# Masked key blocks as constant rows, a narrower bias, one transpose for a group's maxima, and more buffers

## The chip, the cores and the metric

The program runs on one core of a Trainium2 chip. The metric is the device time of one execution in microseconds, the median of three runs. The profile is of one further execution; its span goes from the first to the last instruction.

## The reference

The input is `x` of 16 batches, 512 tokens, 128 channels. Each batch goes through two attentions and a mixture of experts:

```python
x = x + LN(attn0(LN(x)))     # 16 heads of 8, rotary q and k, + rel_bias_table[bucket(q - k)], causal
x = x + LN(ffn(LN(x)))       # ffn: u = h + attn1(LN1(h)) (16 heads of 8, causal, no bias, no rotary)
                             #      u + moe(LN2(u)): 8 experts of 128 -> 256 -> 128, top 2 of 8 per token
```

The relative bias is one constant per head from a distance of about 113 tokens on, so only keys near the query need a bias of their own; keys after the query are masked.

## The kernel before

**Scores.** Each attention (b, l), with l = 0 for the first and 1 for the second, has 8 pairs of heads in 4 groups of 2 pairs (4 heads). Query and key, split into three bf16 parts that are multiplied crosswise, lie as 48 rows (`ROWS` = 6 slots of 8) in `q_stack` and `k_stack`; one head of a pair (e = 0) in partitions 0 to 63, the other (e = 1) in 64 to 127. So the two matmuls of a pair use different halves of the array.

**Maxima.** `max_piece` computes scores with queries on the partitions, a tile of 128 queries by 128·(tile+1) keys (L1106). For l = 1 it adds a mask to the last 128 keys with two matmuls per head against halves of an identity (`eyes`), 128 and 64 columns wide (L1111). VectorE takes the maxima per query (L1631; for l = 0 with the bias added, L1637 and L1648). `split_max` on GpSimd splits a group's maxima into three bf16 parts (L1502 to L1505, 4 instructions). `turn_max` turns them into rows with 8 transposes of 128x6 (L1120), ScalarE copies 6x1024 to `m_rows` (L1340), and two DMAs on SyncE's queue put them as rows 48 to 50 into `q_stack` (L973).

**Probabilities.** `exp_piece` computes the scores again, keys on the partitions, with the three rows of maxima in the contraction (51 rows, `STACK`, L1136). For l = 0 it adds the bias with 6 matmuls per head and tile: three bf16 parts, each in two halves of 64 keys (L1144, widths 176 and 240, or 128 and 64 in the last tile). For l = 1 it adds the mask, 64 and 128 columns (L1150). ScalarE takes the exponential (L1356). `values` multiplies with v (L1168) into one bank, `ctxT` copies it out.

**Order.** A list of steps with due times (`every_step`) goes through a list scheduler (`in_time`) that uses estimated costs per step and engine (`parts_of`), dependences (`needs`), 7 PSUM banks and a small price for PE to change between wide and other work; it writes the order of each of the five in-order queues before the kernel is built. Attentions run in the order (0,0), (1,0), (0,1), (2,0), (1,1) and so on to (15,1). The maxima run three groups ahead of the exponentials, so while the exponentials of an l = 0 attention run, the maxima are mostly those of an l = 1 attention, and the other way round. The steps of the setup: band of the bias table to DRAM and back (`band_in`), `split_bias` on VectorE, `consts`, and 48 DMAs that clear `h_sorted` (`clear`, L1015).

**Experts.** Tokens of up to three batches are scattered to expert-sorted rows in DRAM (`scatter`, GpSimd indirect DMAs, L1519, from `normed[2]`, which is the buffer of `normed[0]`), read back in tiles of 128 (`fetch_h`), with the expert's weights of 384 KB per tile (`fetch_w`, L989 to L991, 3 buffers, `WBUF`). `up` (L1224, 8 matmul passes), tanh (L1390), `mul` on VectorE (L1772, L1777), `down` (L1233, 4 passes). 177 tiles in all; 7 sets, the last of one batch. `gather` (L1529) reads the results back.

## Time and profile before

| | us |
|---|---|
| median of 3 runs | 2315.74 (2309.4 to 2319.61) |
| the profiled execution's own time | 2318.61 |
| its span | 2316.8 |
| PE busy with matmuls | 1831.5 (79%) |
| VectorE busy | 1426.5 (62%) |
| ScalarE busy | 1146.6 (49%) |
| GpSimd busy | 1031.1 (45%) |
| DMA | 262.95 MB, 113 GB/s |
| mean granted TensorE clock | 0.898 of full speed |

Matmul ends are modelled and overlap their successors; the spacing of matmuls is read from the starts. A matmul row in the trace is one instruction; the two heads of a pair start 3 to 4 ns apart and run together, so below "a pair" is counted as one stream of columns.

### The profile page before, as it was taken

The numbers are of one execution on the slowest core, as the hardware profiler recorded it, in microseconds if no ns is written. First come the engines' busy times: TensorE is split into PE (matmuls) and PEld (weight loads), VectorE is DVE, ScalarE is ACT, GpSimd is POOL, SyncE is SP. The second block draws the span as 40 slices with busy tenths as digits, with TensorE's granted clock in tenths as the row PEclk, the third lists the DMA queues.
The fourth block names the chain that finished last, engine by engine and source line by source line (L and its number), as shares of the span: only waits on it lengthen the run. The fifth ranks groups of instructions, "written<-read, shape, count | busy, mean of one in ns | idle before, by whom it ended". The sixth has DMA issues, their size and how long they took to land.

```text
span 2316.8 us, 62832 instructions
## 1 busy us (share of the span) xinstructions
PE 1831.5 (79%) x23633; PEld 1190.0 (51%) x23633; DVE 1426.5 (62%) x4745; ACT 1146.6 (49%) x1721; POOL 1031.1 (45%) x1469
## 2 busy tenths in 40 slices
PE   1377898979788989888998979798888978868533
PEld 0245454546465656455565636465555646545433
DVE  1753767676758575757766675767676666446412
ACT  0155556556556565545564645555545554525111
POOL 3306335353535353453635364545535353546532
PEclk9589798989899999989898989899998989989767
DMA  9923333433354534445454435354444635374533
GB/s 165 272 63 75 84 71 75 84 70 72 98 114 114 118 94 106 103 111 129 112 129 114 107 100 132 103 127 107 114 120 106 151 96 131 103 177 134 152 115 93
DMA packets 209319, 262.95 MB, mean 113 GB/s; under 512 B 23259, under 2 KB 166780, under 8 KB 202876
## 3 DMA queue, kind: packets, MB, share of 16 engines
q1 hardware_dynamic: 197228, 240.12, 43.2%
q0 software_dynamic: 8192, 16.79, 2.6%
q8 instruction: 190, 3.11, 0.6%
q10 hardware_dynamic: 3600, 2.03, 0.3%
q14 instruction: 109, 0.89, 0.1%
HBM read 158.65 MB, written 98.63 MB: 111 GB/s over the span
## 4 chain that ended last, share of the span: by engine, by line
PE 37%; POOL 17%; DMA 13%; issue 12%; SPq 10%; DVE 6%; ACT 2%; ACTq 2%; POOLq 0%; DVEq 0%
PE single L1168 7%; PE banks L1144 7%; DMA h_sorted<-normed,rows_u 6%; DMA q_stack<-q_bounce 5%; PE banks L1224 4%; PE banks L1106 4%; PE banks L1136 4%; POOL y_rows L1529 3%; SPq L952 3%; POOL normed L1439 2%; PE banks L1233 2%; SPq L1015 2%; POOL h_sorted L1519 2%; POOL rstd L1435 2%; ACTq L1250 2%
## 5 line engine op out<-in xcount | busy, mean ns | idle before, releaser
L1356 ACT ACTIVATE probs<-banks 128x1024 f32<-128x1024 f32 (+2 forms) x768 | 665.2, 879 | 480.5 <-PE banks L1144 301.6
L1631 DVE TENSOR_REDUCE top<-banks 128x2 f32<-128x768 f32 (+3 forms) x384 | 395.7, 1044 | 201.2 <-PE banks L1111 199.2
L1168 PE MATMUL single<-probs,v_aug 128*32 128x512 f32 (+3 forms) x4096 | 392.5, 473 | 4.5 <-ACT probs L1356 4.2
L1136 PE MATMUL banks<-q_stack,k_stack 51*128 51x512 bf16 (+3 forms) x2048 | 316.4, 315 | 84.7 <-ACT probs L1356 37.0
L1106 PE MATMUL banks<-k_stack,q_stack 48*128 48x384 bf16 (+3 forms) x2048 | 301.3, 321 | 96.3 <-DMA q_stack<-q_bounce 45.3
L1144 PE MATMUL banks<-bias_kq,halves_bf 64*128 64x176 bf16 (+1 forms) x6144 | 304.4, 236 | 0.0
L1502 POOL CAST m_parts<-top 128x16 bf16<-128x16 f32 x128 | 27.3, 213 | 552.1 <-DVE top L1631 356.3
L1144 PEld LDWEIGHTS banks<-bias_kq,halves_bf 64*128 64x128 bf16 x6144 | 252.4, 96 | 34.5 <-issue 5.6
L1224 PE MATMUL banks<-hT_tile,wbuf 128*128 128x128 f32 x1416 | 218.3, 304 | 53.2 <-issue 45.7
L1224 PEld LDWEIGHTS banks<-hT_tile,wbuf 128*128 128x128 f32 x1416 | 189.8, 210 | 91.2 <-issue 68.9
L1648 DVE CUSTOM_DVE_ANT_0 near_sum<-banks,bias_qk,far_max 128x256 f32<-128x256 f32 x512 | 227.7, 482 | 9.0
L1519 POOL DMA_INDIRECT h_sorted<-normed,rows_u x128 | 130.1, 1016 | 209.9 <-DMA h_sorted<-normed,rows_u 159.3
L1637 DVE TENSOR_REDUCE far_max<-banks 128x2 f32<-128x256 f32 (+1 forms) x256 | 142.0, 555 | 121.3 <-PE banks L1106 120.0
L1136 PEld LDWEIGHTS banks<-q_stack,k_stack 51*128 51x128 bf16 x2048 | 102.1, 95 | 204.3 <-issue 80.8
L1106 PEld LDWEIGHTS banks<-k_stack,q_stack 48*128 48x128 bf16 x2048 | 96.3, 97 | 212.3 <-issue 108.9
L1340 ACT ACTIVATE m_rows<-banks 6x1024 bf16<-6x1024 bf16 x128 | 128.4, 1004 | 125.6 <-PE banks L1120 125.3
L1648 DVE CUSTOM_DVE_ANT_0 near_sum<-banks,bias_qk 128x128 f32<-128x128 f32 (+1 forms) x512 | 151.2, 354 | 61.7 <-PE banks L1106 60.3
L1529 POOL DMA_INDIRECT y_rows<-y_sorted,rows_y x128 | 124.6, 973 | 121.2 <-DMA y_sorted<-y_tiles 65.6
L1772 DVE SCALAR_TENSOR_TENSOR gated<-gated,banks 128x256 f32<-128x256 f32 x177 | 74.2, 419 | 165.6 <-ACT gated L1390 165.1
L1390 ACT ACTIVATE gated<-banks 128x256 f32<-128x256 f32 x177 | 67.7, 383 | 176.5 <-PE banks L1224 175.8
L1168 PEld LDWEIGHTS single<-probs,v_aug 128*32 128x32 f32 x4096 | 91.6, 111 | 98.5 <-issue 34.6
L1120 PE MATMUL banks<-eye_bf,m_parts 128*6 128x128 bf16 x1024 | 87.1, 235 | 65.5 <-POOLq L1506 58.2
(152 smaller groups left out, 3023.9 us busy)
## 6 DMA issues: line engine op xcount, KB each, us to landing
wbuf<-in_expert_weights SPq DMA_DIRECT2D x177, 384.0 KB, 3.4
k_stack<-k_bounce SPq DMA_DIRECT2D x64, 384.0 KB, 7.8
q_stack<-q_bounce SPq DMA_DIRECT2D x64, 384.0 KB, 9.2
k_bounce<-k_parts SPq DMA_DIRECT2D x64, 192.0 KB
q_bounce<-q_parts SPq DMA_DIRECT2D x64, 192.0 KB
h_sorted<-y_tiles SPq DMA_DIRECT2D x48, 256.0 KB, 3.8
h_tiles<-h_sorted SPq DMA_DIRECT2D x177, 64.0 KB, 2.1
y_sorted<-y_tiles SPq DMA_DIRECT2D x39, 256.0 KB, 3.9
```

The costliest lines, as they stand in the source:

```text
L1106: ins = mm(slot[:, e, keys * pr:keys * (pr + 1)], q_stack[p][rows(e, ROWS), pair, P * tile:P * tile + P], k_stack[p][rows(e, ROWS), pair, ...
L1136: ins = mm(slot[:, e, at:at + queries], k_stack[p][rows(e), pair, P * tile:P * tile + P], q_stack[p][rows(e), pair, P * tile:T], start=Tru ...
L1144: ins = mm(slot[:, e, at + first:at + last], eyes[rows(e, 64), a, :], bias_kq[rows(e, 64), part, a, pair, first:last], start=False, stop=( ...
L1168: ins = mm(single[32 * j:32 * j + 2 * VCOL, P * kt:T], v_flat[WHEN[b, l] % 2][:, at:at + 2 * VCOL], probs[:, prob_index(b, l, g, kt) % PBU ...
L1224: ins = mm(slot[:, 0, TILE * j:TILE * j + TILE], wbuf[:, i % WBUF, P * j:P * j + P], hT_tile[:, chunk % 2, TILE * (n % CHUNK):TILE * (n % ...
L1340: nc.scalar.activation(m_rows[:, g % 2, :], slot[:, 0, :].bitcast(BF16)[0:2 * MROWS, 0:GP * T], ACT.Copy).then_inc(m_copied, 1)
L1356: nc.scalar.activation(dst, src, ACT.Exp, scale=SCALE).then_inc(exp_done, 1)
L1519: nc.gpsimd.indirect_dma_start(h_sorted[k % 2].rearrange("i p c -> (i p) c"), bass.IndirectOffsetOnAxis(ap=rows_u[:, b % 2, i:i + 1], axis=0),
L1529: nc.gpsimd.indirect_dma_start(y_rows[:, i // NT, i % NT, :], None, y_sorted[SET_OF[b] % 2], bass.IndirectOffsetOnAxis(ap=rows_y[:, b, i:i ...
L1631: nc.vector.tensor_reduce(dst, scores, AX_X, ALU.max).then_inc(maxed[1], 1)
L1637: nc.vector.tensor_reduce(far_max[:, tile - 2, h0:h0 + count], scores[:, :, 0:keys - NEAR], AX_X, ALU.max).then_inc(far_maxed, 1)
L1648: nc.vector.tensor_tensor_reduce(out=near_sum[:, nears[0] % NBUF, 0:near], in0=slot[:, e, keys * (r + 1) - near:keys * (r + 1)], in1=bias_ ...
```

## The change

- **Blocks.** `q_stack` and `k_stack` get 12 constant rows (`BLOCKS` = 3·NT) between the 48 and the 3 of the maxima. A row is 1 on a block of later keys and -1e30 on the block of earlier queries, for 4 halves of 128 and 8 halves of 64 tokens, so whole masked blocks of 64x64 (and 32x32 within them) come out of the score matmul itself. `FIXED` is 60, `STACK` 63. The rows are written once at the start by a new step `blocks` of 8 DMAs from a constant, and the first maxima wait for them. What is left to add is a 64x64 triangle: the mask matmuls are 64 + 64 columns in both places instead of 128 + 64.
- **Bias.** The first two bf16 parts go together in one matmul (32 keys times two parts in 64 rows, `eye32`), in 4 pieces 144 columns wide (`WIDE32`), and the last part in 2 pieces 176 wide (`WIDE64`): still 6 matmuls per head and tile.
- **Maxima.** `m_parts` is laid out so that one transpose of 128x48 replaces the 8; ScalarE copies 48x128; the two DMAs write 24 pieces of 256 bytes each.
- **Buffers.** `WBUF` 3 to 5, `HBUF` 3 to 4, `PBUF` (probabilities) 3 to 4, a third `normed` buffer of its own, so that norm 0 of the next batch no longer waits for the scatters. `rank` takes one PSUM bank instead of two.
- **Planner.** The costs of `max`, `exp` and `turn_max` are lowered and `blocks` gets one.
- **Setup.** The bias is read back in six smaller DMAs (1.3 MB instead of 1.9 MB), and `split_bias` handles fewer elements. One load more on ScalarE's queue.

```diff
-STACK = ROWS + MROWS
+BLOCKS = 3 * NT
+FIXED = ROWS + BLOCKS
+STACK = FIXED + MROWS
-LOW, HIGH = 176, 240
+WIDE64, WIDE32 = 176, 144
-PBUF = 3
+PBUF = 4
-WBUF = 3
-HBUF = 3
+WBUF = 5
+HBUF = 4
+    steps.insert(steps.index(("consts",)) + 1, ("blocks",))
-        "turn_max": [("pe", 0.8, 0), ("act", 1.0, 0), ("sp", 1.4, 2.0)],
+        "turn_max": [("pe", 0.25, 0), ("act", 0.35, 0), ("sp", 1.4, 2.0)],
+        "blocks": [("sp", 4.0, 2.5)],
-        normed = [sb(f"normed{i}", [P, NT, C]) for i in range(2)]
-        normed.append(normed[0])
+        normed = [sb(f"normed{i}", [P, NT, C]) for i in range(3)]
+                def blocks(s):
+                    sp.wait_ge(consts_ready, 1)
+                    sp.wait_ge(stack_cleared, 1)
+                    for p in range(2):
+                        for e in range(2):
+                            for i, stack in enumerate((k_stack[p], q_stack[p])):
+                                sp.dma_start(stack[64 * e + ROWS:64 * e + FIXED, :, :],
+                                             blocks_bf[BLOCKS * i:BLOCKS * (i + 1), :].unsqueeze(1).broadcast_to(
+                                                 [BLOCKS, PAIRS, T])).then_inc(blocks_in, 16)
...
-                            for a, first in ((0, 0), (1, P // 2)):
+                            for a in range(2):
+                                last = keys * (pr + 1) - 64 * (1 - a)
                                 for e in range(2):
-                                    ins = mm(slot[:, e, keys * (pr + 1) - P + first:keys * (pr + 1)], eyes[rows(e, 64), a, :],
-                                             mask_qk[rows(e, 64), a, first:P], start=False, stop=(a == 1))
+                                    ins = mm(slot[:, e, last - 64:last], eye64(e, a), mask_qk[rows(e, 64), :], start=False, stop=(a == 1))
...
-                    for r in range(GP):
-                        for t in range(NT):
-                            ins = transpose(view[0:2 * MROWS, T * r + P * t:T * r + P * t + P],
-                                            m_parts[:, g % 2, t, 2 * MROWS * r:2 * MROWS * (r + 1)], eye_bf[:, :])
+                    ins = transpose(slot[:, 0, :].bitcast(BF16)[0:GH * MROWS * NT, 0:P],
+                                    m_parts[:, g % 2, :, :, :, :].rearrange("p e i r t -> p (e i r t)"), eye_bf[:, :])
...
-                            for part in range(3):
-                                for a in range(2):
-                                    first = P // 2 if a == 1 and part > 0 else 0
-                                    last = min((LOW, HIGH)[a], queries)
-                                    for e in range(2):
-                                        ins = mm(slot[:, e, at + first:at + last], eyes[rows(e, 64), a, :],
-                                                 bias_kq[rows(e, 64), part, a, pair, first:last], start=False,
-                                                 stop=(part == 2 and a == 1))
+                            for a in range(4):
+                                first, last = 32 * a, min(32 * a + WIDE32, queries)
+                                for e in range(2):
+                                    mm(slot[:, e, at + first:at + last], eye32(e, a), bias_two[rows(e, 64), pair, 0:last - first],
+                                       start=False, stop=False)
+                            for a in range(2):
+                                first, last = 64 * a, min(64 * a + WIDE64, queries)
+                                for e in range(2):
+                                    ins = mm(slot[:, e, at + first:at + last], eye64(e, a), bias_last[rows(e, 64), pair, 0:last - first],
+                                             start=False, stop=(a == 1))
                         else:
-                            for a, last in ((0, P // 2), (1, P)):
+                            for a in range(2):
                                 for e in range(2):
-                                    ins = mm(slot[:, e, at:at + last], eyes[rows(e, 64), a, :], mask_kq[rows(e, 64), a, 0:last],
-                                             start=False, stop=(a == 1))
+                                    ins = mm(slot[:, e, at + 64 * a:at + 64 * a + 64], eye64(e, a), mask_kq[rows(e, 64), :], start=False,
+                                             stop=(a == 1))
...
                 def norm(s, b, n):
                     if n == 0:
                         if b >= 1:
-                            pool.wait_ge(normed_turned, latest(s, ("to_channels", 0), ("to_channels", 2)))
-                        done = sum(t[0] == "scatter" for t in steps[:place[s]])
-                        if done:
-                            pool.wait_ge(scattered, 16 * done)
+                            pool.wait_ge(normed_turned, turn["to_channels", b - 1, 0])
                         apply(normed[0], x[b % 2], 0, 0).then_inc(normed_ready, 1)
```

## Rows read from the trace of the kernel before

**Rows 1.** Windows: us, busy us of each engine (instructions), granted clock, DMA share, GB/s.
```profile
126.00:248.00 122.00, 99.71 (x1518) 64.68 (x1520) 67.68 (x242) 62.06 (x80) 42.12 (x66) 0.89 0.36 76
245.00:2100.00 1855.00, 1593.41 (x21140) 1019.76 (x21137) 1235.48 (x4073) 1019.60 (x1506) 855.26 (x1255) 0.93 0.45 108
2100.00:2317.00 217.00, 108.68 (x849) 90.38 (x848) 74.67 (x276) 51.34 (x115) 90.48 (x103) 0.74 0.42 125
```
**Rows 2.** Windows: exponentials of l = 0, of l = 1, and a slow one of l = 1.
```profile
1250.10:1312.60 62.50, 56.03 (x863) 37.84 (x861) 36.31 (x81) 33.55 (x49) 28.11 (x46) 0.97 0.49 114
1312.60:1370.00 57.40, 47.73 (x565) 26.39 (x563) 47.05 (x200) 33.84 (x50) 29.16 (x40) 0.94 0.42 97
1699.90:1762.10 62.20, 48.20 (x557) 27.01 (x555) 43.83 (x176) 34.63 (x50) 38.12 (x52) 0.89 0.40 95
```
**Rows 3.** Groups by shape: count, busy us and mean ns, idle before, releaser.
```profile
L1144 PE MATMUL banks<-bias_kq,halves_bf 64*128 64x176 bf16 x3840 | 254.1, 241 | 0.0
L1144 PE MATMUL banks<-bias_kq,halves_bf 64*128 64x240 bf16 x768 | 104.4, 268 | 0.0
L1144 PE MATMUL banks<-bias_kq,halves_bf 64*128 64x128 bf16 x1024 | 48.6, 215 | 0.0
L1144 PE MATMUL banks<-bias_kq,halves_bf 64*128 64x64 bf16 x512 | 35.4, 189 | 0.0
L1111 PE MATMUL banks<-halves_bf 64*128 64x128 bf16 x1024 | 112.7, 226 | 0.0
L1111 PE MATMUL banks<-halves_bf 64*128 64x64 bf16 x1024 | 99.7, 194 | 0.0
L1150 PE MATMUL banks<-halves_bf 64*128 64x128 bf16 x1024 | 111.1, 223 | 0.0
L1150 PE MATMUL banks<-halves_bf 64*128 64x64 bf16 x1024 | 101.5, 199 | 0.7 <-issue 0.7
L1120 PE MATMUL banks<-eye_bf,m_parts 128*6 128x128 bf16 x1024 | 87.1, 235 | 65.5 <-POOLq L1506 58.2 <-issue 2.7 <-ACT probs L1356 1.5
```
**Rows 4.** Timeline of PE at 507 us: start us, us; the first row's form stands for all twelve.
```profile
507.15 0.65 PE L1144 MATMUL banks<-bias_kq,halves_bf 64*128 64x176 bf16 x12
507.63 0.28 PE L1106 MATMUL banks<-k_stack,q_stack 48*128 48x256 bf16 x2
```
**Rows 5.** Timeline of PE at 505 us, the last tile of an l = 1 piece.
```profile
505.42 0.22 PE L1136 MATMUL banks<-q_stack,k_stack 51*128 51x128 bf16 x2
505.48 0.25 PE L1150 MATMUL banks<-halves_bf 64*128 64x64 bf16 x4
505.57 0.22 PE L1136 MATMUL banks<-q_stack,k_stack 51*128 51x128 bf16 x2
```
**Rows 6.** Timeline of PE: the transposes of a group's maxima.
```profile
509.33 0.61 PE L1120 MATMUL banks<-eye_bf,m_parts 128*6 128x128 bf16 x8 [0.30 <-POOLq L1506]
```
**Rows 7.** Timeline of PE at 363 us: 8 columns against 128x128 weights.
```profile
363.02 0.29 PE L1206 MATMUL banks<-taken,counting 128*128 128x8 bf16 x6
363.18 0.24 PE L1209 MATMUL banks<-taken,counting 128*128 128x8 bf16 x4
```
**Rows 8.** Waits, whole trace: us in total, times, longest us.
```profile
PE banks L1120 <- POOLq L1506: 58.2, 23, 9.2
PE banks L1106 <- DMA q_stack<-q_bounce: 45.3, 11, 7.6
POOL normed L1439 <- DMA h_sorted<-normed,rows_u: 23.2, 9, 9.4
PE banks L1136 <- DMA q_stack<-m_rows: 20.8, 2, 19.3
```
**Rows 9.** Waits of PE in 2170 to 2300 us.
```profile
PE banks L1216 <- DMA h_tiles<-h_sorted: 27.0, 2, 26.5
PE banks L1224 <- issue: 24.2, 17, 5.3
```
**Rows 10.** Groups: the copy of the turned maxima, and a 128x128 copy.
```profile
L1340 ACT ACTIVATE m_rows<-banks 6x1024 bf16<-6x1024 bf16 x128 | 128.4, 1004 | 125.6 <-PE banks L1120 125.3
L1400 ACT ACTIVATE y_tiles<-banks 128x128 f32<-128x128 f32 x177 | 48.4, 273 | 51.8 <-PE banks L1233 49.3
```
**Rows 11.** Timeline of SyncE's queue in the setup; DMA issues: KB each, us to landing.
```profile
74.89 39.81 SPq L1015 DMA_DIRECT2D h_sorted<-y_tiles x38
...
h_tiles<-h_sorted SPq DMA_DIRECT2D x177, 64.0 KB, 2.1
```

More of the change, by code:

```diff
@@ L255, in parts_of @@
         tile, _, pairs = MAX_PIECES[i]
-        pe = pairs * (0.11 + 0.05 * tile + 0.09 * l) + 0.05
+        pe = pairs * (0.11 + 0.05 * tile + 0.06 * l) + 0.05
         dve = (0.29, 0.48, 0.69, 0.82)[tile] * 2 * pairs if l == 0 else (0.7, 1.22, 0.95, 1.22)[tile]
@@ L261, in parts_of @@
         tile, _, pairs = EXP_PIECES[i]
-        pe = pairs * (0.11 + 0.035 * (3 - tile) + (0.45 if tile < 3 else 0.3) * (l == 0) + 0.09 * l) + 0.05
+        pe = pairs * (0.11 + 0.035 * (3 - tile) + (0.39 if tile < 3 else 0.22) * (l == 0) + 0.06 * l) + 0.05
         return [("pe", pe, 0), ("act", (1.02, 0.81, 1.02, 0.6)[tile], 0)]
@@ L382, in needs @@
         out.append((("project_q", 0, 0), "dve"))
+    elif kind == "blocks":
+        out.append((("consts",), "dve"))
     elif kind == "to_channels":
@@ L472, in needs @@
         out.append((("stats", b, 2 if n == 3 else n), "pool"))
-        if n in (0, 4):
-            for k in (("to_channels", 0), ("to_channels", 2)):
-                if latest(step, *k):
-                    out.append((latest(step, *k), "pe"))
-            if latest(step, "scatter"):
-                out.append((latest(step, "scatter"), "pool"))
+        if n in (0, 4) and b >= 1:
+            out.append((("to_channels", b - 1, (0, 2)[n == 4]), "pe"))
+        if n == 4 and b >= 1:
+            out.append((("scatter", b - 1, 2 * NT - 1), "pool"))
         if n == 1:
@@ L657, in shape_constants @@
     bucket = np.where(n < 0, BUCKETS, bucket)
-    assert (bucket[n >= LOW - P // 2 + 1] == BUCKETS - 1).all() and HIGH == LOW + P // 2
+    assert (bucket[n >= WIDE64 - P // 2 + 1] == BUCKETS - 1).all() and WIDE64 - WIDE32 == P // 4
     forward = (np.arange(BUCKETS + 1)[:, None] == bucket[None, :])
     eye = np.eye(P)
-    causal = np.where(np.arange(P)[:, None] > np.arange(P)[None, :], MASKED, 0.0)
-    two = lambda x: np.concatenate([np.tile(x[:P // 2], (2, 1)), np.tile(x[P // 2:], (2, 1))], axis=1)
+    triangle = np.where(np.arange(P // 2)[:, None] > np.arange(P // 2)[None, :], MASKED, 0.0)
+    wide64, wide32 = np.zeros((P // 2, 3 * P // 2)), np.zeros((P // 2, 7 * P // 4))
+    wide64[:, P // 2:P] = np.eye(P // 2)
+    wide32[:, 3 * P // 4:P] = np.tile(np.eye(P // 4), (2, 1))
+    pieces = np.tile(np.concatenate([wide64, wide32, triangle, triangle.T], axis=1), (2, 1))
+    at = np.arange(T)
+    later = [(at // P == t) & (at % P >= P // 2) for t in range(NT)]
+    earlier = [(at // P == t) & (at % P < P // 2) for t in range(NT)]
+    later += [(at // (P // 2) == t) & (at % (P // 2) >= P // 4) for t in range(2 * NT)]
+    earlier += [(at // (P // 2) == t) & (at % (P // 2) < P // 4) for t in range(2 * NT)]
+    blocks = np.concatenate([np.array(later) * 1.0, np.array(earlier) * MASKED])
     ids = np.tile(np.arange(EXPERTS), NT)
@@ L672, in shape_constants @@
         "eye": f(eye),
-        "halves": f(np.stack([two(causal), two(causal.T), two(eye)], axis=1)),
+        "pieces": f(pieces), "blocks": f(blocks),
         "counting": f(np.stack([np.triu(np.ones((P, P)), 1), np.ones((P, P))], axis=1)),
@@ L709, in sandwich @@
         eye_bf = sb("eye_bf", [P, P], BF16)
-        halves_bf = sb("halves_bf", [P, 3, 2, P], BF16)
-        mask_kq, mask_qk, eyes = (halves_bf[:, i, :, :] for i in range(3))
+        sizes = [3 * P // 2, 7 * P // 4, P // 2, P // 2]
+        PIECE_COLS = sum(sizes)
+        pieces_bf = sb("pieces_bf", [P, PIECE_COLS], BF16)
+        wide64, wide32, mask_kq, mask_qk = (pieces_bf[:, sum(sizes[:i]):sum(sizes[:i + 1])] for i in range(4))
         counting = sb("counting", [P, 2, P], BF16)
@@ L1554, in split_bias @@
                 def split_bias(s):
-                    dve.wait_ge(half_read, 64)
-                    n = 0
-                    for half in range(2):
-                        whole = bias_half[half]
-                        for part in range(3):
-                            nc.vector.tensor_copy(bias_kq[:, part, half, :, :], whole).then_inc(bias_split, 1)
-                            n += 1
-                            if part < 2:
-                                dve.wait_ge(bias_split, n)
-                                step(nc.vector.tensor_tensor(whole, whole, bias_kq[:, part, half, :, :], ALU.subtract))
+                    dve.wait_ge(part_read, 16 * 6)
+                    step(nc.vector.tensor_copy(bias_two[:, :, :], whole32))
+                    step(nc.vector.tensor_tensor(whole32, whole32, bias_two[:, :, :], ALU.subtract))
+                    for e in range(2):
+                        second = slice(64 * e + 32, 64 * e + 64)
+                        ins = nc.vector.tensor_copy(bias_two[second, :, :], whole32[second, :, :])
+                    ins.then_inc(bias_split, 1)
+                    for part in range(2):
+                        step(nc.vector.tensor_copy(bias_last[:, :, :], whole64))
+                        step(nc.vector.tensor_tensor(whole64, whole64, bias_last[:, :, :], ALU.subtract))
+                    nc.vector.tensor_copy(bias_last[:, :, :], whole64).then_inc(bias_split, 1)
                 def stats(s, b, n):
```

75 lines of the change are left out of this document (42 added, 33 removed).

## The prediction

> **What bounds the kernel now.** I read the windows of the whole run first. From 245 to 2100 us the kernel is in its steady state, and there TensorE is busy 1593 of 1855 us (86%), VectorE 67%, the others less [rows 1]. Before it lies a setup of about 126 us and behind it a drain of 217 us in which TensorE is busy half the time. I then cut the steady state where the exponentials change from one kind of attention to the other [rows 2]. While the exponentials of an l = 0 attention run (and the maxima of an l = 1), TensorE is busy 56.0 of 62.5 us, 90%: TensorE sets the pace, VectorE has 36 us. While those of an l = 1 attention run, TensorE is busy 47.7 of 57.4 us and VectorE 47.1: two engines are equally loaded and neither is full. So a microsecond taken off TensorE is worth nearly a microsecond in the first kind of stage and about half of one in the second.
>
> The second thing to see is what a matmul costs. Its listed duration (189 to 268 ns [rows 3]) is latency; the price is the distance between starts. Twelve bias matmuls, six per head, 5·176 + 240 = 1120 columns per head, take from 507.15 to 507.63 [rows 4]: 0.48 us, 0.43 ns a column, so the two heads run side by side and the columns of one head set the time at the clock's upper level of 2.4 GHz (1120 / 2.4 = 467 ns). Mask matmuls of 64 and 128 columns together take 0.09 us (505.48 to 505.57) [rows 5]; 192 / 2.4 is 80 ns. Nothing but columns is paid there, although each matmul has its own weights. The eight transposes take 0.61 us, of which the last one's latency is 0.22: 0.39 / 7 = 56 ns each [rows 6].
>
> **The change part by part**, first in time of TensorE at 2.4 GHz.
>
> *Bias.* Columns before, from the counts [rows 3], halved for the two heads: (3840·176 + 768·240 + 1024·128 + 512·64) / 2 = 512,000. After: 128 pairs (16 batches by 8) times three tiles of 4·144 + 2·176 = 928 and one of 128 + 96 + 64 + 32 + 128 + 64 = 512, so 128·3296 = 421,900. Saved 90,100 columns, 37.5 us. The number of matmuls is the same. This lies in the l = 0 exponentials.
>
> *Masks.* Each of two places has 1024 matmuls of 128 columns that become 64 wide [rows 3]: 512·64 = 32,800 columns each, 13.7 us each. That of the maxima of l = 1 lies in the l = 0 exponentials, the other in those of l = 1. More rows in the contraction (48 to 60, 51 to 63) add no column.
>
> *Transposes.* 7 of 8 go, in 128 groups: 896·56 ns = 49.4 us [rows 3, 6], half in each kind of stage. One with 48 columns of weights instead of 6 streams the same 128 columns.
>
> Sum: 37.5 + 13.7 + 24.7 = 75.9 us in the first kind of stage, 13.7 + 24.7 = 38.4 in the second, 114 in all. The mean granted clock in the steady state is 0.93 [rows 1], and work done at the lower level costs double, so I divide by 0.93: 81.6 and 41.3. How much is realized is my choice: 0.85 in the first (90% busy), 0.5 in the second (83% busy, VectorE level with it). That gives 69.4 + 20.7 = 90 us. Bounds: 0.5 and 0 below, 1 and 1 above, so 41 to 123.
>
> The price of a narrow matmul is the disputed part. The trace has no run of several narrow pairs in a row. Bounds: columns alone, or the price of a pair of 128 as a floor, 56 to 60 ns (505.42 to 505.48 [rows 5], and the transposes [rows 6]), say 58. I take columns, because 10 matmuls of 8 columns against full 128x128 weights start 0.16 / 6 = 27 ns apart [rows 7], and so do the 64-column ones before a 128 [rows 5]; 64 columns need 27 ns. The Trainium skill ("TensorE: Matmul & The Clock Gate", section "Back-to-back issue gap") says that a stream of weight loads and matmuls sustains about 81 ns a matmul at 128 columns, and that the bare formula leaves out the weight loads. By it no width under 190 columns would save anything and the sum of 114 would be 80. The trace disagrees: 58 ns at 128 columns and 27 ns below.
>
> *ScalarE.* The copy of 6x1024 takes 1004 ns, one of 128x128 takes 273 [rows 10]; 128 times the difference is 94 us off an engine that is busy 34 of 62 us [rows 2]. I price it at nothing: cover is the whole stage. It shortens the way from maxima to exponentials by 0.7 us, which is started more than a group ahead.
>
> *DMAs of the maxima.* 24 pieces of 256 bytes instead of 3 of 2 KB, the same two issues. The nearest row lands 64 KB in 2.1 us [rows 11], so the landing is between nothing less and 2 us more, with over 10 us of cover. Nothing. If that cover were gone, TensorE would stand before L1136; it does so twice now [rows 8].
>
> *GpSimd.* Same four instructions per group. The third `normed` buffer removes waits of 23.2 us for scatters, and TensorE stands 58.2 us before L1120, waiting for GpSimd's `split_max` [rows 8]. Part of that queue becomes free; but the scatters themselves, the longer item there, stay in it. Bounds 0 and 23; together with the deeper buffers in the steady state I take 6. The waits for `q_stack` after its bounce (45.3 us [rows 8]) stay: the stack is free only when the attention two before it is done, and a shorter group makes that window narrower, not wider.
>
> *Drain.* Before `up` TensorE waits 24.2 us in 17 waits between 2170 and 2300 for weights that nothing but a free buffer holds back [rows 9]. Five buffers instead of three let two more loads run ahead. The 27.0 us before L1216 are the scatter and reading back, and stay. I take half, 12; bounds 0 and 24.
>
> *Setup.* `split_bias` gets shorter, but TensorE's 19.3 us wait before the first exponential [rows 8] is for SyncE's queue, which is 39.8 us in its clears, 1.05 us apiece [rows 11]. Eight more issues at 0.4 to 1 us add 3 to 8 us there; in the planner's books they displace ten clears of 0.4 us that really cost 1.05 each, and the cheaper `turn_max` comes before some more. I take 0, bounds -8 and +8.
>
> Total: 90 + 12 + 6 = 108 us. Against the profiled execution's own 2318.6 us that is 2210.6; the median is 2.9 us lower, so the forecast is **2208 us** (-4.7%). This case's own range is 2180 to 2235.
>
> **Rivals.**
> - *The waits take over (2269 us).* The order changes, VectorE and the stack's reload become the pace, and only half of the first stage's saving shows, none of the second, and 6 us of drain: 41 + 6 = 47. For it: VectorE at 47.1 of 57.4 us [rows 2], and the 45.3 us for the stack [rows 8]. Against it: the first kind of stage, with two thirds of the saving, is 90% TensorE.
> - *More comes than is taken off (2161 us).* All of 123 us is realized, 12 in the drain, and 20 of the waits before L1120, since GpSimd is no longer held by norm 0: 155. For it: ScalarE too is relieved of 94 us, and shorter groups leave fewer half-clock stretches. Against: the second kind of stage has no engine that would let it.
> - *Narrow matmuls are not cheaper (2264 us).* With a floor of 58 ns a pair, tiles 0 to 2 of the bias still save 78 ns each, 384 times (30 us); the last tile loses 58 ns, 128 times (7.4); the masks lose 30 ns, 512 times in each place (15.4). First stage 22.6 - 15.4 + 24.7 = 31.9, second 9.3; over 0.93 and by the same shares 29 + 5 = 34, with the 18 others 52. The rule of 81 ns from the page named above would end near 2241, with 77 us.
> - *The clock (2335 us, slower).* TensorE works less and gives the clock away. The stage at 77% busy has a clock of 0.89 where its sisters at 83 and 90% have 0.94 and 0.97 [rows 2]. If the steady state fell from 0.93 to 0.86, its 1593 us of TensorE time would grow by 1593·(0.93/0.86 - 1) = 130 us and eat the gain with some over. It cancels it from about 0.87 on. Against: TensorE's share stays above 80% if the stages shrink with its work, and at 83% the clock was 0.94.
>
> **How the numbers follow.** Chances: forecast 0.45, more 0.18, waits take over 0.17, narrow floor 0.10, clock 0.06, no change for reasons that I don't see 0.04. The range that leaves out no more than the last two and the edges is 2155 to 2270 us. 0.5% is about what a measurement of this kernel can tell from no change (2304 to 2327): faster 0.90, same 0.04, slower 0.06.
>
> **What would show it.** In the profile after: TensorE's busy time near 1831 - 120 = 1710 us; the group of the maxima's transposes with 128 members; three or four 64-column mask pairs in a row at 27 to 30 ns between starts; the bias matmuls of a tile in 0.39 us; ScalarE's copy of 48x128 under 0.3 us; stages with the exponentials of l = 0 shorter by 4 to 5 us, those of l = 1 by 1 to 2; waits before L1224 in the drain halved; and the granted clock still 0.92 or more between setup and drain. It would be wrong if the stages of l = 1 grow, if waits before the maxima's transpose or for `q_stack` take up what TensorE loses, or if the clock drops.

## The result

Beside each other on one chip the changed kernel takes **2239.8 us** (median of 4 runs, 2237.3 to 2244.6), the kernel before 2314.1; the ratio is 0.968 (0.965 to 0.971), 3.2% faster. The forecast was 2208 us, the range 2155 to 2270. The profiled execution takes 2241.8 us, its span is 2240.0, 76.8 less than before.

The windows of the changed kernel that answer to [rows 1]; the second runs from the first exponentials of l = 1 to the end of the last attention, at 2065.5 us (the one of before was cut at 2100, 40 us ahead of that end). Columns as there.

```profile
127.00:246.00 119.00, 94.11 (x1447) 57.12 (x1441) 66.72 (x247) 55.69 (x79) 43.62 (x67) 0.84 0.40 86
246.50:2065.50 1819.00, 1522.68 (x20699) 956.46 (x20699) 1245.85 (x4148) 956.09 (x1546) 888.46 (x1279) 0.93 0.47 113
2065.50:2240.00 174.50, 63.65 (x465) 57.62 (x465) 50.95 (x190) 28.58 (x74) 73.02 (x78) 0.70 0.40 121
```

The granted clock in the steady state is the 0.93 of before. The profile's page gives TensorE's busy time as 1712.1 us, the prediction said near 1710:

```profile
PE 1712.1 (76%) x22737; PEld 1086.8 (49%) x22737; DVE 1409.5 (63%) x4745; ACT 1053.5 (47%) x1721; POOL 1046.8 (47%) x1469
```

So 119 us of TensorE's work went, and only 77 of the span. 43 us have become idle time of TensorE. Where they lie is seen by cutting both traces wherever the exponentials change from one kind to the other. That makes 14 stretches of each kind; for each kind the line shown is their sum, with the mean behind it. First the kernel before, l = 1 from 248.3 to 1913.2 us, then l = 0 from 296.2 to 1985.8:

```profile
sum 837.20, PE 692.37 PEld 397.36 DVE 633.15 ACT 491.41 POOL 423.55; mean PE 49.46 PEld 28.38 DVE 45.22 ACT 35.10 POOL 30.25
...
sum 900.30, PE 817.00 PEld 563.31 DVE 541.20 ACT 476.77 POOL 366.19; mean PE 58.36 PEld 40.24 DVE 38.66 ACT 34.05 POOL 26.16
```

The changed kernel, l = 1, then l = 0:

```profile
sum 823.10, PE 655.90 PEld 374.04 DVE 622.32 ACT 455.71 POOL 442.53; mean PE 46.85 PEld 26.72 DVE 44.45 ACT 32.55 POOL 31.61
...
sum 856.60, PE 759.68 PEld 507.63 DVE 542.71 ACT 431.40 POOL 362.16; mean PE 54.26 PEld 36.26 DVE 38.76 ACT 30.81 POOL 25.87
```

In the l = 0 exponentials TensorE has 57.3 us less and the stretches are 43.7 shorter. In those of l = 1 it has 36.5 less and they are only 14.1 shorter: its idle time there grew from 144.8 to 167.2 us (sum less PE). The rest of the 76.8: the first stretch, with the l = 0 exponentials of two batches, 121.7 to 119.2; the last two attentions of l = 1, 153.7 to 139.3; what is behind the last attention, 177.3 to 174.5; and the setup, 0.7 longer.

The stages that answer to [rows 2]: l = 0, l = 1, and the slow one. In the slow one the clock fell from 0.89 to 0.82, and it grew from 62.2 to 67.1 us although TensorE has less to do in it. Its wait for GpSimd before the turn of the maxima grew there from 6.9 to 15.8 us.

```profile
1220.90:1280.60 59.70, 53.88 (x841) 36.44 (x837) 40.10 (x100) 31.26 (x51) 29.64 (x45) 0.97 0.52 129
1280.60:1334.80 54.20, 45.78 (x545) 24.70 (x543) 47.38 (x206) 31.41 (x51) 28.29 (x40) 0.94 0.45 106
1651.00:1718.10 67.10, 47.27 (x524) 25.07 (x522) 44.20 (x183) 32.25 (x50) 38.72 (x52) 0.82 0.43 104
```

The matmuls themselves did what was said of them. Groups by shape of the changed kernel: the bias (L1176, L1181), the masks (L1149, L1186) and the one turn of a group's maxima (L1154), against [rows 3]:

```profile
L1176 PE MATMUL banks<-bias_two,pieces_bf 64*128 64x144 bf16 x3072 | 162.9, 225 | 0.0
L1181 PE MATMUL banks<-bias_last,pieces_bf 64*128 64x176 bf16 x1536 | 123.5, 240 | 0.0
L1149 PE MATMUL banks<-pieces_bf 64*128 64x64 bf16 x2048 | 109.8, 195 | 0.0
L1186 PE MATMUL banks<-pieces_bf 64*128 64x64 bf16 x2048 | 109.0, 194 | 0.0
L1154 PE MATMUL banks<-eye_bf,m_parts 128*48 128x128 bf16 x128 | 30.6, 241 | 81.0 <-POOLq L1540 79.8 <-ACT v_aug L1354 0.4 <-DVE hidden L1813 0.2
```

And the timeline of TensorE: start, length, line and form.

```profile
485.82 0.42 PE L1176 MATMUL banks<-bias_two,pieces_bf 64*128 64x144 bf16 x8
486.08 0.32 PE L1181 MATMUL banks<-bias_last,pieces_bf 64*128 64x176 bf16 x4
...
540.52 0.22 PE L1186 MATMUL banks<-pieces_bf 64*128 64x64 bf16 x4
540.58 0.33 PE L1143 MATMUL banks<-k_stack,q_stack 60*128 60x384 bf16 x2
```

Eight bias matmuls, four pairs of 144 columns, start 0.26 us before the next line: 65 ns a pair, where 144 columns at 2.4 GHz are 60. Two pairs of 64 columns take 0.06 us, 30 ns a pair, where their columns are 27. The rival of a floor of 58 ns a pair is refuted. In the stretches from 290.7 to 336.7 and from 1220.9 to 1280.6 us the four pairs of 144 columns mostly take 0.25 us and the two of 176 behind them 0.15, so 0.40 a tile where 0.39 was foretold.

The Trainium skill ("TensorE: Matmul & The Clock Gate", section "Back-to-back issue gap") gives about 81 ns for each matmul of a stream at 128 columns, weight loads counted. The trace disagrees here too, with 65 ns for a pair of 144 and 30 for a pair of 64, each with weights of its own. The prediction put the time by that rule near 2241 us (2239 by its own way of adding up), and 2239.8 came out. That the two agree is chance: the matmuls don't cost what the rule says.

What grew are waits. The whole trace of the changed kernel, to be held against [rows 8] (L1154 is the old L1120, L1143 the old L1106), and GpSimd's wait for a scatter to land:

```profile
PE banks L1154 <- POOLq L1540: 79.8, 36, 12.0
PE banks L1252 <- DMA h_tiles<-h_sorted: 78.8, 6, 42.9
PE banks L1143 <- DMA q_stack<-q_bounce: 59.9, 15, 14.9
...
POOL h_sorted L1553 <- DMA h_sorted<-normed,rows_u: 131.2, 49, 11.0
```

The turn of the maxima waits 79.8 us for GpSimd, where it was 58.2; the stacks' reload 59.9, where it was 45.3. The longest wait for GpSimd, in the timelines of GpSimd and then TensorE:

```profile
1800.36 0.96 POOL L1553 DMA_INDIRECT h_sorted<-normed,rows_u  x1 [4.18 <-DMA h_sorted<-normed,rows_u]
1804.54 0.96 POOL L1553 DMA_INDIRECT h_sorted<-normed,rows_u  x1 [3.22 <-DMA h_sorted<-normed,rows_u]
1807.52 0.96 POOL L1553 DMA_INDIRECT h_sorted<-normed,rows_u  x1 [2.02 <-DMA h_sorted<-normed,rows_u]
1810.51 0.96 POOL L1553 DMA_INDIRECT h_sorted<-normed,rows_u  x1 [2.03 <-DMA h_sorted<-normed,rows_u]
1811.47 0.26 POOL L1536 CAST m_parts<-top 128x16 bf16<-128x16 f32 x1
```
```profile
1800.74 0.22 PE L1186 MATMUL banks<-pieces_bf 64*128 64x64 bf16 x4
1812.92 0.27 PE L1154 MATMUL banks<-eye_bf,m_parts 128*48 128x128 bf16 x1 [11.96 <-POOLq L1540]
```

GpSimd's queue holds four scatters ahead of `split_max`. Each is 0.96 us of work, but each waits until the one before it has landed, 2.0 to 4.2 us, and `split_max` starts right behind the last of them, without a wait of its own. TensorE stands for 12 us behind it.

Behind the last attention (waits of TensorE in 2065.5 to 2240 us, against [rows 9]) the weights come sooner, and the tokens don't:

```profile
PE banks L1252 <- DMA h_tiles<-h_sorted: 61.2, 2, 42.9
PE banks L1260 <- issue: 10.1, 7, 4.2
```

24.2 us before `up` became 10.1; but in the same stretch (2139.5 to 2316.8 us of before, in which the wait for h_tiles is 39.6 us, 26.5 of it at the end) that for the last tokens grew to 61.2. Most of what TensorE no longer waits or works at this place went into the next wait.

### The profile page after: what moved, and what is told of

Same layout as the page of the kernel before. It is cut to its first block and busy times, and to the rows that moved or that the text cites. A ratio compares the mean times of both kernels' runs of the same rounds, so it can differ in the third digit from the quotient of the medians.

```text
span 2240.0 us, 61021 instructions
## 1 busy us (share of the span) xinstructions
PE 1712.1 (76%) x22737; PEld 1086.8 (49%) x22737; DVE 1409.5 (63%) x4745; ACT 1053.5 (47%) x1721; POOL 1046.8 (47%) x1469
## 5 line engine op out<-in xcount | busy, mean ns | idle before, releaser
L1143 PE MATMUL banks<-k_stack,q_stack 60*128 60x384 bf16 (+3 forms) x2048 | 295.3, 320 | 126.7 <-DMA q_stack<-q_bounce 59.9
L1204 PE MATMUL single<-probs,v_aug 128*32 128x512 f32 (+3 forms) x4096 | 387.8, 468 | 5.0 <-ACT probs L1393 4.3
L1170 PE MATMUL banks<-q_stack,k_stack 63*128 63x512 bf16 (+3 forms) x2048 | 309.8, 313 | 74.4 <-ACT probs L1393 23.5
L1536 POOL CAST m_parts<-top 128x16 bf16<-128x16 f32 x128 | 32.9, 257 | 577.5 <-DVE top L1667 319.8
L1260 PE MATMUL banks<-hT_tile,wbuf 128*128 128x128 f32 x1416 | 214.4, 300 | 31.6 <-issue 21.2
L1553 POOL DMA_INDIRECT h_sorted<-normed,rows_u x128 | 131.4, 1027 | 198.0 <-DMA h_sorted<-normed,rows_u 131.2
L1143 PEld LDWEIGHTS banks<-k_stack,q_stack 60*128 60x128 bf16 x2048 | 95.0, 96 | 235.2 <-issue 113.4
L1170 PEld LDWEIGHTS banks<-q_stack,k_stack 63*128 63x128 bf16 x2048 | 101.1, 94 | 212.1 <-issue 95.5
L1176 PE MATMUL banks<-bias_two,pieces_bf 64*128 64x144 bf16 (+4 forms) x4096 | 201.9, 218 | 0.2 <-issue 0.2
L1176 PEld LDWEIGHTS banks<-bias_two,pieces_bf 64*128 64x128 bf16 x4096 | 159.5, 95 | 30.9 <-issue 4.1
L1181 PE MATMUL banks<-bias_last,pieces_bf 64*128 64x176 bf16 (+2 forms) x2048 | 154.9, 230 | 0.0
L1269 PE MATMUL banks<-wbuf,hidden 128*128 128x128 f32 x708 | 129.4, 309 | 7.4 <-DVE hidden L1813 5.6
```

The lines of the kernel that those rows point to most:

```text
L1143: ins = mm(slot[:, e, keys * pr:keys * (pr + 1)], q_stack[p][rows(e, FIXED), pair, P * tile:P * tile + P], k_stack[p][rows(e, FIXED), pair ...
L1170: ins = mm(slot[:, e, at:at + queries], k_stack[p][rows(e), pair, P * tile:P * tile + P], q_stack[p][rows(e), pair, P * tile:T], start=Tru ...
L1176: mm(slot[:, e, at + first:at + last], eye32(e, a), bias_two[rows(e, 64), pair, 0:last - first], start=False, stop=False)
L1181: ins = mm(slot[:, e, at + first:at + last], eye64(e, a), bias_last[rows(e, 64), pair, 0:last - first], start=False, stop=(a == 1))
L1204: ins = mm(single[32 * j:32 * j + 2 * VCOL, P * kt:T], v_flat[WHEN[b, l] % 2][:, at:at + 2 * VCOL], probs[:, prob_index(b, l, g, kt) % PBU ...
L1260: ins = mm(slot[:, 0, TILE * j:TILE * j + TILE], wbuf[:, i % WBUF, P * j:P * j + P], hT_tile[:, chunk % 2, TILE * (n % CHUNK):TILE * (n % ...
```

## The experiments

Twelve kernels, in three sets of four, each set on one chip with the kernel before beside it. The last column is the difference from the changed kernel by the ratios (ratio less 0.9681, times 2314.1 us). An interval of a ratio is 0.003 to 0.005 to either side, and the changed kernel has one of 0.003 too; together that is 9 to 14 us to either side of a difference. So a difference under 10 us is none and one of 14 hardly any.

| kernel | median us | ratio to before (95%) | us against changed |
|---|---|---|---|
| old_buffers | 2272.9 | 0.9816 (0.9771 to 0.9861) | +31 |
| old_costs | 2274.9 | 0.9858 (0.9807 to 0.9909) | +41 |
| more_l0 | 2256.0 | 0.9759 (0.9716 to 0.9803) | +18 |
| more_l1 | 2243.4 | 0.9699 (0.9662 to 0.9737) | +4 |
| no_far | 2233.9 | 0.9622 (0.9586 to 0.9658) | -14 |
| scatter_two | 2200.3 | 0.9486 (0.9459 to 0.9512) | -45 |
| pbuf3 | 2244.8 | 0.9675 (0.9644 to 0.9707) | -1 |
| wbuf3 | 2267.3 | 0.9762 (0.9733 to 0.9792) | +19 |
| eight_turns | 2262.0 | 0.9759 (0.9722 to 0.9797) | +18 |
| two_more_l0 | 2218.8 | 0.9588 (0.9551 to 0.9625) | -22 |
| two_order | 2200.7 | 0.9500 (0.9464 to 0.9536) | -42 |
| switch4 | 2266.3 | 0.9775 (0.9735 to 0.9815) | +22 |

In more_l0, more_l1, eight_turns, no_far, scatter_two and two_more_l0 nothing that the planner reckons with is changed, so the order of the work stays. In two_order a due time is changed, but the planner arrives at the same order in all five queues, so this kernel repeats scatter_two on another chip: 2200.7 us after 2200.3, and ratios of 0.9500 and 0.9486. The other five have another order; of TensorE's 2888 steps between 784 (wbuf3) and 1892 (old_costs) stand in another place.

**The price of TensorE's time: more_l0 and more_l1.** Two pairs of matmuls more per tile, that add zeros: 512 tiles by 2 pairs by 96 columns, 41 us at 2.4 GHz (80 ns a tile), in the exponentials of one kind.

```
+   for _ in range(2):
+       for e in range(2):
+           mm(slot[:, e, at:at + 96], eye64(e, 0), wide32[rows(e, 64), P:P + 96], start=False, stop=False)
```

> The changed kernel with two more pairs of 96 columns of zeros per tile in the exponentials of l = 0, same order; adds 512 times 2 times 40 ns, 41 us at full clock, 44 at the mean clock, of TensorE time and changes no result. Theory A (a share of 0.85 of TensorE's time counts there): 37 us more than the changed kernel, 2277. Rival, that TensorE's time counts by little over a half everywhere, as the result over all suggests (76 of 119 us): 28 us more, 2268.

> The same zeros in the exponentials of l = 1, 41 us at full clock. Theory A (a share of 0.5): 22 us more than the changed kernel, 2262. Rival, the same share everywhere: 28 us more, 2268. If these stages have another pace altogether, under 10 us more.

Measured: +18 us, a share of 0.44 of the 41 us, and +4 us, a share of 0.1. The intervals are wide, 0.14 to 0.74 and up to 0.37, but they leave out the prediction's 0.85 and 0.5. more_l0 came out below its theory and its rival, more_l1 in the third case, under 10 us. The sums over the 14 stretches, more_l1 in l = 1, then more_l0 in l = 1 and in l = 0:

```profile
sum 822.60, PE 687.92 PEld 411.12 DVE 620.33 ACT 457.70 POOL 442.47; mean PE 49.14 PEld 29.37 DVE 44.31 ACT 32.69 POOL 31.61
```
```profile
sum 812.60, PE 657.44 PEld 372.52 DVE 622.85 ACT 458.28 POOL 442.44; mean PE 46.96 PEld 26.61 DVE 44.49 ACT 32.73 POOL 31.60
...
sum 877.40, PE 791.76 PEld 543.70 DVE 543.03 ACT 433.55 POOL 365.08; mean PE 56.55 PEld 38.84 DVE 38.79 ACT 30.97 POOL 26.08
```

In l = 1, 32.0 us more of TensorE's work leave the stretches 0.5 us shorter: all of it lies in time in which TensorE waited anyway. In l = 0, 32.1 us more make them 20.8 us longer, and the stretches of l = 1 behind them come out 10.5 us shorter. So the work isn't cheap where it is added, 0.65 of it shows there; a part comes back in the next stage. The waits for the stack (59.9 us in the changed kernel) and for GpSimd (79.8 us) show part of the absorbing, the first in more_l0, the second in more_l1:

```profile
PE banks L1143 <- DMA q_stack<-q_bounce: 39.3, 10, 13.3
```
```profile
PE banks L1154 <- POOLq L1544: 61.1, 29, 9.8
```

The clock may have a part in it. The first stretch of l = 1, changed kernel:

```profile
246.50:290.70 44.20, 37.46 (x489) 17.34 (x487) 35.26 (x132) 28.33 (x42) 17.24 (x33) 0.91 0.18 44
```

and more_l1:

```profile
245.10:288.70 43.60, 38.01 (x615) 19.66 (x613) 35.34 (x132) 28.08 (x41) 17.18 (x32) 0.96 0.18 44
```

126 more matmuls, 0.55 us more busy time, and a granted clock of 0.96 in place of 0.91, which is more of the stretch at 2.4 rather than 1.2 GHz. But more_l0, which adds nothing in this stretch, has 43.4 us there at 0.92, so the clock isn't shown to be what shortens it. Over whole runs the mean granted clock is 0.900 to 0.903 in more_l1 and 0.893 to 0.895 in the changed kernel. How much of the absorbed work is the clock's and how much the waits' was not taken apart.

**The turns alone: eight_turns.** Same order, but eight turns of six columns of weights and the copy on six rows again.

```
-   ins = transpose(slot[:, 0, :].bitcast(BF16)[0:GH * MROWS * NT, 0:P], m_parts[:, g % 2, ...], eye_bf[:, :])
+   for r in range(GP):
+       for t in range(NT):
+           ins = transpose(view[0:2 * MROWS, T * r + P * t:T * r + P * t + P],
+                           m_parts[:, g % 2, t, 2 * MROWS * r:2 * MROWS * (r + 1)], eye_bf[:, :])
```

> The changed kernel with the group's maxima turned by eight small matmuls and copied on eight rows, as before the change, in place of one matmul and one copy. By the sum of the prediction the turns are 49 us of TensorE's time and worth 40 us (rival: 2270 to 2290 us). By the shares that the added matmuls measured (0.08 of them in the one kind of stage, 0.37 in the other), and the turns lying in both, it is 10 to 20 us: 2250 to 2262 us (my theory).

Measured: +18 us by the ratios, 22 by the medians, 26 in the profiled spans. TensorE's busy time went from 1712.1 to 1761.2 us, by the 49 that the prediction had worked out, ScalarE's from 1053.5 to 1143.6. The sums of l = 1, then of l = 0:

```profile
sum 826.70, PE 676.03 PEld 394.37 DVE 622.50 ACT 495.48 POOL 439.15; mean PE 48.29 PEld 28.17 DVE 44.46 ACT 35.39 POOL 31.37
...
sum 870.70, PE 777.03 PEld 527.00 DVE 542.23 ACT 470.70 POOL 348.93; mean PE 55.50 PEld 37.64 DVE 38.73 ACT 33.62 POOL 24.92
```

20.1 us of work cost 3.6 us in l = 1, 17.3 us cost 14.1 in l = 0. The same picture with real work, at a share of 0.4 to 0.5 in all; in the l = 0 stretches alone it is 0.8. The kernel puts ScalarE's longer copies back too (90 us of its time), so the 18 us are the price of turns and copies together; what the copies cost alone wasn't tried. This was my theory; the rival, the prediction's own shares, asked for (24.7·0.85 + 24.7·0.5)/0.93 = 36 us; its text says 40.

**What the pace is in l = 1: no_far and scatter_two.** no_far leaves out VectorE's reductions over the far keys of layer 0, so the maxima are those of fewer keys (`if tile >= 2` before the reduction becomes `if False`). scatter_two has two semaphores for the scatters, taken in turn, so that two may be under way:

```
-   if turn[s] > 1:
-       pool.wait_ge(scattered, 16 * (turn[s] - 1))
+   half = (turn[s] - 1) % 2
+   if turn[s] > 2:
+       pool.wait_ge(scattered[half], 16 * ((turn[s] - 1) // 2))
```

> The changed kernel without the VectorE reductions of the far keys in layer 0 (tile 2 and 3 take the maxima of the last keys alone), so the queries' maxima are those of fewer keys; TensorE's matmuls are all still there. It takes some 140 us of VectorE's 1409 us away. If VectorE's reductions set the pace of the score groups in the stages where the added matmuls cost only 0.08 and 0.37 of themselves (my theory), the time falls to 2140 to 2200 us, and the idle time of TensorE before the matmuls of the maxima falls with it. If the pace is set by the queue of GpSimd, the stacks' transfers and the clock (rival), it stays within 10 us of the changed kernel, 2230 to 2250 us.

> The changed kernel with two semaphores for the scatters, so that two may be on their way and GpSimd does not wait for the one before. If the wait of TensorE for GpSimd's split of the maxima (79.8 us in the changed kernel's profile, with the split queued behind scatters) is on the path, the time falls by 20 to 40 us to 2200 to 2220 us, and that wait falls to about 50 us. If other work only takes its place (rival), the time stays within 8 us of 2240 and TensorE's wait moves to other rows.

no_far: 163 us of VectorE's time less (1246.3 busy after 1409.5), 14 us of time by the ratios and 6 by the medians, which is hardly any: my theory, which wanted 40 or more, fell, and the 2233.9 us lie in the rival's range. VectorE was as busy as TensorE there, but its load wasn't what TensorE waited for. scatter_two: 45 us less, more than expected, with not one instruction less. Its waits, as above (L1156 and L1145 are L1154 and L1143 of the changed kernel, L1254 and L1557 are L1252 and L1553):

```profile
PE banks L1254 <- DMA h_tiles<-h_sorted: 71.3, 7, 38.9
PE banks L1145 <- DMA q_stack<-q_bounce: 68.5, 18, 14.2
...
PE banks L1156 <- POOLq L1543: 43.2, 29, 6.8
...
POOL h_sorted L1557 <- DMA h_sorted<-normed,rows_u: 35.2, 12, 10.7
```

and its sums in l = 1 and l = 0:

```profile
sum 794.10, PE 648.69 PEld 367.99 DVE 623.66 ACT 456.21 POOL 446.57; mean PE 46.34 PEld 26.29 DVE 44.55 ACT 32.59 POOL 31.90
...
sum 853.30, PE 758.60 PEld 506.10 DVE 542.99 ACT 431.97 POOL 358.34; mean PE 54.19 PEld 36.15 DVE 38.78 ACT 30.85 POOL 25.60
```

29.0 of the 44.9 us of span come in the stretches of l = 1, 3.3 in those of l = 0, 9.2 behind them. The wait before the turn of the maxima fell from 79.8 to 43.2 us. The slow stage of l = 1 above, 67.1 us at a clock of 0.82 in the changed kernel, takes 57.3 here, and the wait for GpSimd in it 8.2 us in place of 15.8:

```profile
1629.50:1686.80 57.30, 45.06 (x522) 23.44 (x520) 44.09 (x182) 32.34 (x50) 38.76 (x51) 0.88 0.49 121
```

So in l = 1 the pace of the changed kernel is to a good part GpSimd's queue, in which `split_max` stands behind scatters that wait for each other. The length of that wait alone doesn't tell the price: it is 63.8 us in pbuf3, which is no faster than the changed kernel, and 58.8 in old_costs, which is 41 us slower.

**Whether TensorE's time then counts for more: two_more_l0.** scatter_two and the added pairs of more_l0 together.

> Two scatters on their way at once, and the two pairs of 96 columns of zeros added to each tile of layer 0's exponentials (41 us at the full clock). On the changed kernel they cost 16 us; two scatters at once took 38 to 44 us off. If GpSimd's wait was what hid them, they now cost more, 25 to 40 us over the kernel with two scatters: 2225 to 2240 us (theory). If the rising clock and other waits hide them as before (rival), 12 to 20 us: 2212 to 2220 us.

18.5 us over scatter_two by the medians, 24 by the ratios, after 16 to 18 on the changed kernel. The spans differ by 18.6. Against two_order, which has the order of scatter_two and ran beside it, it is 18 by the medians and 20 by the ratios. That is the rival's band, 12 to 20, or its edge by all but one of these figures; whether the share rose from 0.44 to something above is within the intervals. A small rise isn't excluded; for a share near one nothing speaks.

**The buffers: old_buffers, wbuf3, pbuf3.** old_buffers has the three of each kind of before, `normed` shared and the waits of the norms as before; wbuf3 has only WBUF at 3, pbuf3 only PBUF.

```
-   PBUF = 4
-   WBUF = 5
-   HBUF = 4
+   PBUF = 3
+   WBUF = 3
+   HBUF = 3
```

> The changed kernel with the buffers of before (WBUF, HBUF and PBUF 3, norm 0 again waiting for the scatters, two normed buffers). Theory A, that the missing gain is lost to GpSimd's queue and the stack's reload, which deeper buffers do not touch: 2240 to 2250 us, TensorE's wait before the maxima's transpose 70 to 85 us as in the changed kernel. Theory B, that the deeper weight buffers cost something, because their loads run beside the reload of the stacks: 2220 to 2235 us, and TensorE's wait for q_stack back from 60 to about 45 us. Theory C, that the buffers give the 18 us of the forecast and the columns less: 2255 to 2262 us.

> The changed kernel with three buffers of the experts' weights rather than five (four of the tokens and four of the exp's output stay). If the experts' weights carry the 33 us that all the old buffers cost (rival of pbuf3), 2260 to 2275 us with the wait of the up matmuls longer; else 2235 to 2248 us.

> The changed kernel with three buffers of weights of the attention (exp's output) rather than four; the buffers for the experts stay at five and four. All the old buffers together cost 33 us. If the exp's output buffers carry that (theory), 2260 to 2275 us, with the loss in all stages alike; if the experts' buffers do (rival), 2235 to 2248 us.

With all the old buffers the kernel takes 31 us longer, where the prediction had 12 + 6; that is more than any of the three theories of old_buffers foretold. With PBUF alone at 3 it takes the same time, the rival's case, and with WBUF alone at 3 it takes 19 to 28 us longer (30 in the spans). In wbuf3 nearly all of it lies at the end: from the last but one batch's exponentials of l = 1 to the end, changed kernel 313.8 us, wbuf3

```profile
1928.90:2269.80 340.90, 191.92 (x1729) 149.76 (x1725) 134.32 (x420) 98.15 (x200) 158.59 (x186) 0.77 0.45 127
```

with 24.7 us in 19 waits before `up` for nothing that the profile shows, in place of 21.2 in 10. These waits grew by 3.5 us and the stretch by 27, so most of it isn't in them: TensorE is busy 191.9 us in place of 170.8 for the same kind of work, at a granted clock of 0.77 in place of 0.79. Behind the last attention alone these waits are 19.6 us in 14, in place of 10.1 in 7, and the stretch is 187.4 us in place of 174.5; so here five buffers do what the prediction expected of them.

The old_buffers kernel loses elsewhere: 29 us in the l = 0 stretches (885.7 after 856.6), 11 at the end. switch4, which has all the new buffers and only another order, loses in the same places: 22.5 us in the l = 0 stretches (879.1), 10 at the end. So how much of the 31 and of the 19 us is the buffers' own, and how much the other order that comes with them, isn't shown; an old_buffers kernel in the order of the changed one wasn't tried, nor was the kernel before with only the new buffers.

**The order: old_costs, switch4, two_order.** old_costs plans with the costs of before; switch4 changes a price of the planner that the diff leaves at 5; two_order is scatter_two with the due time of batch 14's gathers (the last but one set) later.

```
 old_costs:  -  pe = pairs * (0.11 + 0.05 * tile + 0.06 * l) + 0.05
             +  pe = pairs * (0.11 + 0.05 * tile + 0.09 * l) + 0.05     (and the exp's, and turn_max at 0.8, 1.0)
 switch4:    -  SWITCH = 5
             +  SWITCH = 4
 two_order:  -  (31.8, 0.03, (32.5,))
             +  (31.8, 0.03, (32.95,))
```

> The changed kernel with the planner's costs of before for max, exp and turn_max: the same instructions, another order. Theory A: the order is a matter of chance within 10 us, 2230 to 2250 us. Rival: the lowered costs made the plan too optimistic for GpSimd and the queue, so that waits appear: with the old costs 2215 to 2228 us, and under 60 us of waiting before the maxima's transpose. Other rival: the new costs carry part of the gain, 2255 us or more.

> The changed kernel with the planner's price for going from matmuls of one width to the other at 4 rather than 5: the same instructions in another order. It is the size of what an order that nobody chose for a reason is worth. If old costs lost 35 us because the new ones describe the changed matmuls (theory), this stays within 12 us of the changed kernel, 2228 to 2252 us; if any other order loses as much, since the rest of the written times was fitted to this one (rival), it takes 2255 us or more.

> Two scatters on their way at once, and one of the due times of the last batch's gathers moved from 32.5 to 32.95, so that the gather of the batch before stands behind the last batch's scatters in GpSimd's queue rather than between them. TensorE's last long wait for the tokens of the experts (38.9 us with two scatters) starts from those scatters. If the gather holds the scatters up (theory), the wait falls by 8 to 12 us and the time to 2185 to 2193 us. If the gather's batch is then what TensorE has no work from (rival), 2195 to 2215 us.

The same instructions in the order of the old costs take 41 us longer (35 by the medians). I had meant to read it as the worth of costs that fit the new matmuls. switch4 forbids that: an order changed for no reason of the change loses 22 us, as its rival foretold. Old costs lose more than that, but their difference, 19 us, is hardly outside the two intervals.

two_order doesn't decide between its theory and its rival, though its time lies in the rival's range. The later due time leaves the planner's order as it was: the gathers of batch 14 (L1567) still stand between the scatters of batch 15 (L1557) in GpSimd's queue, as in scatter_two.

```profile
2099.20 0.99 POOL L1557 DMA_INDIRECT h_sorted<-normed,rows_u  x1 [0.31 <-issue]
2100.50 0.98 POOL L1567 DMA_INDIRECT y_rows<-y_sorted,rows_y  x1 [0.30 <-issue]
...
2104.28 1.00 POOL L1557 DMA_INDIRECT h_sorted<-normed,rows_u  x1 [0.30 <-issue]
```

Whether that gather holds the end up stays open. What the run does give is the size of a repetition: 0.4 us by the medians, 3 by the ratios, and 5.7 between the two profiled spans.

## Why the prediction came out

It foretold faster, with a time inside the range and 32 us (1.4%) too low. By its own steps:

- **TensorE's work: right.** 114 us at full clock, 123 at 0.93; 119.4 went. The agreement isn't finer than some 10 us: scatter_two and two_order, the same work in the same order, are busy 1703.0 and 1713.4 us. Narrow matmuls cost their columns; the turns are the 49 us of the prediction (its 896·56 ns would be 50.2; 49.4 is 55 ns each, their spacing in the trace). Copy of the turned maxima 260 ns, foretold under 300.
- **The shares 0.85 and 0.5: the step that failed.** The prediction took an engine's busy share in a stage as a measure of what a microsecond off it is worth. Measured by adding work in the same order they are 0.44 and 0.1, with the turns 0.4 over both kinds. At these rates, as an estimate, the change's matmuls give 18 us for the turns (with their copies) and (37.5 + 13.7)·0.44 + 13.7·0.1 = 24 for bias and masks, 42 in place of 90. old_buffers, which has the change without its buffers, agrees: it is 43 us faster than the kernel before (0.9816 of 2314.1). Inside the l = 0 stretches 0.85 wasn't far off: 0.65 of the work shows there in more_l0, 0.8 in eight_turns, 43.7 of 57.3 us in the change. What the prediction left out is that the stages behind take part of it back, and that in l = 1 TensorE waits for GpSimd (scatter_two takes 29 us off these stretches). A part of the clock's in this is possible and not shown.
- **Buffers, 12 + 6: 31 measured, but with another order in it.** The matmuls came out 48 us below the forecast and the buffers 13 above it, so about a quarter of the first error was offset, by luck. 42 + 31 = 73, against 74 measured. The sum closes better than its parts deserve: old costs alone would take away another 35 to 41 and an order of no meaning 22, so the parts aren't independent, and how much of the gain is this particular order stays open. The prediction had no term for the order.
- **The drain: halved waits as foretold (24.2 to 10.1), yet only 2.8 us behind the last attention,** since TensorE then waits 61.2 rather than 39.6 us for tokens. Set against wbuf3 the same stretch is 12.9 us shorter, where 12 was foretold, and the two attentions before it 14.2 us, which nothing foretold.
- **GpSimd:** its wait for scatters fell (159.3 to 131.2 us), but the wait before the maxima's turn rose by 21.6 and the one for the stack by 14.6, together 36.2 us, where TensorE is idle 42.6 us more. The prediction had named this as a sign of being wrong, and so far it was. It had also written down that the scatters stay in that queue, and gave their waits no price; two under way instead of one are the largest gain that any run showed, 45 us.
- **Terms priced at nothing.** The setup came out 0.7 us longer, as foretold. What ScalarE's shorter copies are worth stays open, since eight_turns changes them together with the turns.
- **Rivals.** "The waits take over", 2269 us, has its mechanism seen (less of the first stage's saving, little of the second, a longer wait for the stack) but held VectorE and the stack's reload for the cause. no_far shows that VectorE isn't it; it had 6 us for the drain where the buffers gave more. "The clock" in the sense of a fall of the whole run is refuted: 0.93 as before (its 2335 us should read 2338 by the prediction's own sum). "More than is taken off" and "narrow matmuls not cheaper" are refuted.

The stages of l = 0 became shorter by 3.1 us each (foretold 4 to 5), those of l = 1 by 1.0 (foretold 1 to 2).

## What to carry to other kernels

A busy share of 80 to 90% doesn't say what a microsecond off that engine is worth: add known work to the stage, in the same order, and read the share from the whole time, not from the stage alone (here 0.44 and 0.1 of the added work, though 0.65 of the first showed in its own stage). Look in the queue of the engine that ends the bound engine's longest wait for what stands ahead of the awaited instruction: here the scatters' waits for each other cost about as much (45 us) as all the matmuls that this change took away were worth (an estimated 42). With a planned order, another order alone moved the time by 1 to 2% (22 and 41 us), so a change that also replans needs a control run with some other order before its gain is put down to a part. And a due time is an input of the planner, not an order: see in the trace that the order did change before the run is read.

## What was not expected of the hardware

Scatters that wait for each other take 3 to 4 us each, of which 0.96 is GpSimd's (1800.36 to 1810.51 us for four starts). With two under way the wait in GpSimd's rows fell from 131.2 to 35.2 us, and no other row of GpSimd's or TensorE's waits grew by more than 19. And adding 126 matmuls to a stretch of 44.2 us left it at 43.6 us, with the granted clock at 0.96 in place of 0.91.
